# An eleven-stage network on one core: the order of ScalarE's work in the S4 and attention front

## The chip, the cores and the metric

The kernel runs on one core of one Trainium2 chip. The metric is the device time of one execution in microseconds, taken as the median of several runs. A profiled execution leaves a trace of every instruction on TensorE (PE, with its weight loads PEld), VectorE (DVE), ScalarE (ACT), GpSimd (POOL) and of the DMAs that SyncE (SP) and ACT issue.

## The reference

The input is turned into `h` by a state-space layer (an S4-like kernel sum), and then four residual blocks follow. Only the first two parts and what hangs on them matter here:

```python
h = _L0_tok_ref(x, log_dt, log_w_real, w_imag, 512)          # 8 x 256 x 512
h = h + _L0_attn_ref(_layernorm(h), W, b)
h = h + _L0_ffn_ref(_layernorm(h), Wr, Wg, Wu, Wd, Wsg, Wsu, Wsd)   # 8 experts, 2 chosen, and a shared one
h = h + _L1_attn_ref(_layernorm(h), ...)                     # lightning attention
h = h + _L1_ffn_ref(_layernorm(h), ...)                      # quantised FFN

def _L0_attn_ref(x, W, b):
    q, k, v = split(x @ W + b)
    qn, kn = q / norm(q, axis=1), k / norm(k, axis=1)
    return qn * sum(kn * v, axis=1, keepdims=True)
```

The first attention needs the sums over the 256 tokens of a sample of q², k² and k·v, per feature and sample, before any q can be scaled.

## The kernel before, in words

All that the change touches lies in `front_stage` (lines 156 to 935 and the DVE block behind it). Each engine has its own list of instructions, written out in order, and waits on semaphores that other engines raise. An engine that waits holds everything behind it in its list.

**The setup.** DVE works out the parameters of the S4 tables (L947 to L1009), scales C (L1013 to L1015), and makes three pairs of tables out of phases: `wrap(h, q)` (L975, L976) reduces a phase, ACT's `wave(h, q)` (L673) takes its sine in one of two buffers, DVE's `damp(h, q)` (L983) multiplies by the decay. ACT meanwhile makes Tanh and Sin of the parameters (L736 to L738), the exponents (L741, L745), and squares of weight pieces: `norm(j)` (L663) takes a 512 KB piece of the expert weights, squares it with a sum per partition, and issues the load of a later piece into the same buffer. There are 42 such pieces, and the sums are needed in part early (columns of the first nine) and in full only in the stage behind the front. Sixteen of them stand in the setup: five ahead of Tanh, five behind the exponents, and one behind each of six waves. After the setup come the squares of the attention weights (L756, loaded by SP at L351 once C is scaled) and their rounded high parts (L769).

**The loop over pairs.** The 256 features of the state are made in 16 steps of 16; two steps are a pair, i = 0 to 7. For step s DVE multiplies tables into E and G (L1034, L1035, L1039, L1042), PE forms the sums over the state (L484), and ACT copies them into h (`take_h`, L678). After the odd step of a pair PE transposes 256 token columns of h (`turn`, L494). DVE takes mean and variance (`pair_means`, L1050, L1053), ACT the square root (`pair_std`, L682), DVE the reciprocal and the normed values (`pair_norm`, L1058, L1063), ACT the fp16 high part (`pair_high`, L689), DVE the low part (`pair_low`, L1068, inside the next odd step), and SP transposes both by DMA (L371). PE then makes q, k and v of that pair in four groups (`qkv(i, fc)`, 36 matmuls each, L511), in two PSUM buffers that ACT empties (`take_qkv`, L698). ACT squares q and k (`squares`, L705, L706), and POOL adds up the sums (L444 to L451). PE's order in round i is: step 2i, qkv(i-2, 2), qkv(i-2, 3), step 2i+1, turn(i), qkv(i-1, 0), qkv(i-1, 1). DVE's is: step 2i, means and norm of pair i-1, step 2i+1 with the low part of pair i-1 in it. The second half of the tables (waves 1,0 to 1,5 with their wraps and damps) is made in rounds 1 to 3. ACT's order is the body that the change edits: take_h(2i), std and high of pair i-1, waves, then the emptying of q, k, v with norms between.

**The end of the loop.** ACT and DVE split the shared expert's weights into high and low parts (`high_shared` L712, `low` L1119), and DVE makes the last sums (`last_sums`), the roots and the coefficient `coef` (L1180).

**The tiles of h.** For each of 16 tiles of 128 tokens PE transposes h and the scaled q (`turn_h` L538, `turn_q` L548), ACT scales q by `coef` (`scale_q`, L827, two of four feature blocks per tile) and copies h (`copy_h`, L850), DVE adds and norms (L1186 to L1208), ACT takes the root and the high part (L835, L842), and SP stores h, transposes the normed rows and stores them (L382, L386, L387). Ahead of all these SP copies the shared expert's parts, 4352 KB, to their place (L377). `copy_h` of tile n waits for the store of tile n-4.

The later stages (shared expert, routed tiles, lightning attention, FFN) are not edited.

Of the kernel before, what the change touches and what calls it, by code (L numbers as in the profile page):

```python
# [20 lines left out]
B, S, D = 8, 256, 512  # L21
# [134 lines left out]
def front_stage(nc, hS, parts, ones, eps, finv, frs, lg, keep, dram, prm, xri, cst, w_d, b_d, wr_d, wn_d, fw_d, e_d, s_d, id_d, tri_d, triu_d, iota_d, tok_d):  # L156

    x_d, h_d, sh_d, y_d = dram
    gates, pos, kdn, kup, ksi, SW = keep
# [5 lines left out]
    NSTEP, NPAIR = CH // GH, CH // GH // 2  # L165
    NT, TT = T // P, TB // P
    NPC_W = 42
# [129 lines left out]
    def norm_pieces(i):  # L297

        a = (16, 18, 22, 26, 30, 34, 38, 40, 42)
        return range(a[i], a[i + 1]) if i < NPAIR else range(0)  # L300
# [23 lines left out]
    with ExitStack() as ctx:  # L324
# [13 lines left out]
        def _(sp):  # L338
# [38 lines left out]
            sp.dma_start(SW[:], swt[:]).then_inc(s_sc, 16)  # L377
# [275 lines left out]
        def _(act):  # L653
            a = nc.scalar
            def norm_piece(j):

                return (early[:, j % 6], j % 6, j // 6) if j < 16 else (wst[:, j % 2], 6 + j % 2, (j - 16) // 2)

            def norm(j):

                x, b, k = norm_piece(j)
                act.wait_ge(s_nl[b], k * 16 + 16)
                a.activation(x, x, ACT.Square, accum_out=wsq[:, column(j):column(j) + 1]).then_inc(s_nq, 1)  # L663
                after = j + 6 if j < 12 else j + 2
                if (j < 12 or j >= 16) and after < NPC_W:
                    act.wait_ge(s_nq, j + 1)
                    x, b, k = norm_piece(after)
                    act.dma_start(x, wn_d[column(after)]).then_inc(s_nl[b], 16)
# [64 lines left out]
            for j in range(5):  # L733
                norm(j)
# [12 lines left out]
            for j in range(5, 10):  # L747
                norm(j)
            for q in range(6):
                wave(0, q)  # L750
                norm(10 + q)
            act.wait_ge(s_nq, 16)
# [9 lines left out]
            for i in range(NPAIR + 2):  # L762
# [7 lines left out]
                if 1 <= i <= NPAIR:  # L770
                    pair_std(i - 1)
                    pair_high(i - 1)
                if i in (2, 3):
                    wave(1, 2 * i - 2)
                    wave(1, 2 * i - 1)
# [3 lines left out]
                if i >= 2:  # L779
# [7 lines left out]
                    for j in todo[0:1]:  # L787
                        norm(j)
# [12 lines left out]
                for j in todo[1 if i >= 2 else 0:3]:  # L801
                    norm(j)
                if 1 <= i <= NPAIR:
# [48 lines left out]
            scale_q(0, (0, 1, 2, 3))  # L852
            copy_h(0)
            copy_h(1)
            for n in range(NT + 1):
# [6 lines left out]
                if n // 2 + 1 < B and n < NT:  # L862
                    scale_q(n // 2 + 1, (0, 1) if n % 2 == 0 else (2, 3))
# [1283 lines left out]
```

## Time and profile before

| what | value |
|---|---|
| median of 3 runs | 1333.16 us (1331.57 to 1336.24) |
| profiled execution, its own time | 1331.8 us |
| its span | 1330.0 us |
| busy PE / DVE / ACT / POOL | 78% / 59% / 42% / 11% of the span |
| setup, to the first step's sums on PE | 0 to 80 us |
| loop over pairs, to `coef` | 80 to 362 us |
| tiles of h, to the shared expert's first matmul | 362 to 429 us |
| the rest | 429 to 1330 us |

A row of the timeline gives start and duration, engine, line, operation, output and inputs, and in brackets how long the engine had been idle and what ended that. A row of the waits gives the total, the number and the longest. Times are of one execution, in microseconds from the span's start.

### The profile page before, as it was taken

What the parts mean: (1) busy time and instruction counts of PE and PEld (TensorE: products, weight loads), DVE (VectorE), ACT (ScalarE), POOL (GpSimd) and SP (SyncE); (2) the same over time, 40 slices, a digit from 0 to 9 for tenths busy, and PEclk for the clock granted to TensorE, in tenths of its full rate; (3) what the DMA queues carried; (4) which work ended last, traced back from release to release, by engine and by line L of the source; (5) the groups of instructions that cost most, each with busy time, mean ns of one, the idle gap of its engine ahead of it and who ended that gap; (6) DMA issues with size and microseconds to landing.
All of it is one profiled execution on the core that took longest, in us unless ns stands there. A gap on an engine that the chain in (4) does not pass through costs nothing. (4 is left out here: it accounts for less than half of the span.)

```text
span 1330.0 us, 18866 instructions
## 1 busy us (share of the span) xinstructions
PE 1036.9 (78%) x6999; PEld 609.7 (46%) x6999; DVE 785.7 (59%) x1275; ACT 564.0 (42%) x902; POOL 151.3 (11%) x125
## 2 busy tenths in 40 slices
PE   0026568887644988888999999679989989976998
PEld 0026457776533533334555555233635445542443
DVE  6897786774766345762222221286776767376995
ACT  5864555444656565452222223353011111106774
POOL 0000033554100000002111110212020000000000
PEclk9987788888855989899999999898998999997999
DMA  6412223213297665356788786937232221012665
GB/s 254 182 55 80 78 74 89 81 48 104 88 253 210 197 203 194 112 178 157 176 181 183 177 176 136 326 84 245 49 103 56 63 65 51 15 48 52 136 128 129
DMA packets 214983, 173.38 MB, mean 130 GB/s; under 512 B 171312, under 2 KB 171696, under 8 KB 214384
## 3 DMA queue, kind: packets, MB, share of 16 engines
q1 hardware_dynamic: 201728, 126.30, 36.5%
q10 hardware_dynamic: 7488, 27.27, 6.1%
q0 software_dynamic: 5680, 18.62, 5.1%
q8 instruction: 59, 0.97, 0.3%
q14 instruction: 28, 0.23, 0.1%
HBM read 100.78 MB, written 25.95 MB: 95 GB/s over the span
## 5 line engine op out<-in xcount | busy, mean ns | idle before, releaser
L626 PE MATMUL fr_ps<-mo_experts,mo_xT 128*128 x936 | 147.6, 315 | 3.7 <-DMA mo_xT<-mo_xg 3.7
L511 PE MATMUL fr_ps<-at_xT,at_W 128*128 128x256 f16 x1152 | 137.7, 284 | 3.4 <-DMA at_xT<-at_xr 3.0
L511 PEld LDWEIGHTS fr_ps<-at_xT,at_W 128*128 128x128 f16 x1152 | 116.5, 102 | 22.2 <-issue 3.3
L626 PEld LDWEIGHTS fr_ps<-mo_experts,mo_xT 128*128 128x128 f16 x936 | 91.9, 98 | 58.4 <-issue 4.5
L100 PE MATMUL fr_ps<-xn,shared_weights 128*128 128x512 f16 (+1 forms) x432 | 103.4, 399 | 12.2 <-ACT mo_si L889 9.4
L1373 DVE SCALAR_TENSOR_TENSOR mo_sir<-fr_ps,mo_expert_factors,mo_sir 128x352 f32<-128x352 f32 x39 | 22.8, 584 | 151.8 <-PE fr_ps L626 151.8
L484 PE MATMUL fr_ps<-s_G,s_E 128*64 128x64 f32 x1024 | 49.7, 280 | 66.5 <-DVE s_E L1042 66.5
L1764 PE MATMUL li_ps<-li_px,li_W 128*128 128x512 f16 x384 | 88.9, 395 | 8.6 <-ACT li_qk L1568 8.6
L460 POOL DMA_INDIRECT mo_xg<-x_rows,mo_lst x39 | 37.0, 949 | 428.8 <-DVE mo_experts L1119 260.7
L639 PE MATMUL fr_ps<-mo_experts,mo_hT 128*128 (+1 forms) x351 | 82.0, 379 | 0.8 <-DMA mo_hT<-mo_hdr 0.8
L484 PEld LDWEIGHTS fr_ps<-s_G,s_E 128*64 128x64 f32 x1024 | 47.1, 188 | 70.0 <-DVE s_E L1042 68.7
L2033 PE MATMUL ff_pa<-ffn_rounded_weights,ff_xqT 128*128 128x512 bf16 x256 | 63.2, 405 | 19.7 <-DMA ff_xqT<-ff_xq 19.6
L100 PEld LDWEIGHTS fr_ps<-xn,shared_weights 128*128 128x128 f16 (+1 forms) x432 | 44.1, 104 | 68.5 <-issue 18.3
L1710 DVE TENSOR_TENSOR li_pt<-li_ps,li_mask 128x384 f32<-128x384 f32 x128 | 61.7, 550 | 18.1 <-PE li_ps L1787 18.0
L1568 ACT ACTIVATE li_qk<-li_ps,li_bqk,li_product_scales 128x512 f32<-128x512 f32 x32 | 24.8, 776 | 101.6 <-PE li_ps L1764 101.6
L727 ACT ACTIVATE mo_experts<-mo_raw,mo_expert_scales 128x704 f16<-128x704 f32 (+1 forms) x48 | 42.0, 893 | 60.4 <-DMA mo_raw<-in_mo_e 56.4
L1764 PEld LDWEIGHTS li_ps<-li_px,li_W 128*128 128x128 f16 x384 | 38.4, 101 | 59.5 <-issue 18.2
L515 PE MATMUL fr_ps<-at_weight_norms,ones 128*128 128x4 f32 x2 | 0.6, 352 | 79.8 <-ACT at_W L759 79.8
L111 PE MATMUL fr_ps<-shared_weights,mo_hd 128*128 128x512 f16 (+1 forms) x216 | 54.0, 404 | 10.8 <-DVE mo_hd L1339 6.0
L2042 PE MATMUL ff_po<-ffn_rounded_weights,ff_gqT 128*128 128x512 bf16 x256 | 57.7, 379 | 1.9 <-DMA ff_gqT<-ff_gq 1.9
L1812 PE MATMUL li_ps<-li_Wo,li_qk 128*128 128x512 f32 x128 | 56.1, 596 | 1.9 <-ACT li_qk L1583 1.9
L1583 ACT ACTIVATE li_qk<-li_ps 128x256 f32<-128x256 f32 x32 | 12.3, 384 | 106.5 <-PE li_ps L1798 106.5
(326 smaller groups left out, 1913.8 us busy)
## 6 DMA issues: line engine op xcount, KB each, us to landing
mo_wn<-in_mo_wn ACTq DMA_DIRECT2D x26, 512.0 KB, 4.1
mo_raw<-in_mo_e SPq DMA_DIRECT2D x32, 352.0 KB, 3.8
tile_rows<-mo_y SPq DMA_DIRECT2D x39, 256.0 KB, 2.6
ffn_weights<-in_ff_w ACTq DMA_DIRECT2D x16, 512.0 KB, 4.3
li_fw<-in_ff_w SPq DMA_DIRECT2D x32, 256.0 KB, 2.7
mo_raw<-in_mo_e SPq DMA_DIRECT2D x16, 384.0 KB, 3.8
mo_wn_early<-in_mo_wn ACTq DMA_DIRECT2D x10, 512.0 KB, 7.1
shared_weights<-mo_shared_parts SPq DMA_DIRECT2D x1, 4352.0 KB, 17.6
```

The lines of the kernel that those rows point to most:

```text
L100: mm = nc.tensor.matmul(ps[0:rows, m], SW[:, a, f], x[:, b, kc], start=(kc + i == 0), stop=(kc == QD - 1 and i == 2))
L111: mm = nc.tensor.matmul(acc[:, i], hd[0:rows, a, i * P:i * P + P], SW[0:rows, b, f], start=(c + n == 0), stop=(c == 5 and n == 2))
L484: mm = t_.matmul(hp[half:half + 64, w, g // 2], Et[:, w, g, :], Gx[:, w, g], start=(n == 0), stop=(n == 1), skip_group_check=True)
L511: mm = t_.matmul(dst, W[:, m, a, kc, fc * P:fc * P + P], x[:, b, kc], start=(kc + n == 0), stop=(kc == QD - 1 and n == 2), skip_group_chec ...
L626: mm = t_.matmul(bank, xTr[i % 3][:, a, kc], AR[:, bass.ds(e, 1), b, f].squeeze(1), start=(kc + n == 0), stop=(kc == QD - 1 and n == 2))
L639: mm = t_.matmul(ps[:, 2 + i % 2], hT_r[r, i % 3, 3 * a + c], AR[r, bass.ds(e, 1), b, f].squeeze(1), start=(c + n == 0), stop=(c == 2 and ...
L727: a.activation(hi, raw, ACT.Copy, scale=wse[:, m:m + 1]).then_inc(s_hi, 1)
L1710: v.tensor_tensor(pt[:, g % 2, j], sc[:, j, 0:SC], mask[:, fc, j], ALU.mult).then_inc(s_mk[j], 1)
L1764: mm = nc.tensor.matmul(dst, W[:, m, a, kc, fc * P:fc * P + P], x[:, b, kc], start=(kc + n == 0), stop=(kc == QD - 1 and n == 2))
L1812: mm = nc.tensor.matmul(dst, at_[:, kc, i * P:i * P + P], Wo[:, kc], start=(kc == 0), stop=(kc == QD - 1))
L2033: mm = nc.tensor.matmul(pa[:, c], xqT[:, w, q], w1[:, q, c * 512:c * 512 + 512], start=(q == 0), stop=(q == QD - 1))
L2042: mm = nc.tensor.matmul(po[:, w], gqT[:, w, q], w2[:, q], start=(q == 0), stop=(q == FK - 1))
```

## The change

ACT's list and one DMA change place; no arithmetic changes.

- In the loop, `pair_std(i)` and `pair_high(i)` move from round i+1 (behind take_h(2i+2)) into round i, behind take_h(2i+1) and a norm or two. The waves 1,2 to 1,5 move along, from the start of rounds 2 and 3 to rounds 1 and 2, behind the high part.
- Ten norms instead of sixteen stand in the setup: two ahead of Tanh, two behind the exponents, six behind the waves. The six others are done in the loop, which has 2, 4, 4, 4, 4, 4, 5, 5 norms in its rounds (before: 2, 4, 4, 4, 4, 4, 2, 2), two instead of one between the third and the fourth emptying.
- `scale_q` of a sample is done a tile earlier: at tile 0 all four blocks of sample 1, and from then on the last two blocks of the sample two tiles ahead at even tiles, and the first two of the next at odd ones.
- The copy of the shared expert's parts is issued by ACT behind the first `scale_q`, not by SP ahead of the stores.

```diff
     def norm_pieces(i):
-        a = (16, 18, 22, 26, 30, 34, 38, 40, 42)
+        a = (10, 12, 16, 20, 24, 28, 32, 37, 42)
...
             sp.dma_start(iota[:], iota_d).then_inc(s_io, 16)
-            sp.dma_start(SW[:], swt[:]).then_inc(s_sc, 16)
...
-            for j in range(5):
+            for j in range(2):
                 norm(j)
             act.wait_ge(s_dve, N_FR)
...
-            for j in range(5, 10):
+            for j in range(2, 4):
                 norm(j)
             for q in range(6):
                 wave(0, q)
-                norm(10 + q)
+                norm(4 + q)
...
-                if 1 <= i <= NPAIR:
-                    pair_std(i - 1)
-                    pair_high(i - 1)
-                if i in (2, 3):
-                    wave(1, 2 * i - 2)
-                    wave(1, 2 * i - 1)
...
-                    for j in todo[0:1]:
+                    for j in todo[0:2]:
                         norm(j)
                     take_qkv(i - 2, 3)
                     squares(i - 2, 1)
...
-                for j in todo[1 if i >= 2 else 0:3]:
+                for j in todo[2 if i >= 2 else 0:3]:
                     norm(j)
+                if i < NPAIR:
+                    pair_std(i)
+                    pair_high(i)
+                if i in (1, 2):
+                    wave(1, 2 * i)
+                    wave(1, 2 * i + 1)
                 if 1 <= i <= NPAIR:
                     take_qkv(i - 1, 0)
...
             scale_q(0, (0, 1, 2, 3))
+            act.wait_ge(s_lo, NSW)
+            act.dma_start(SW[:], swt[:]).then_inc(s_sc, 16)
             copy_h(0)
...
-                if n // 2 + 1 < B and n < NT:
-                    scale_q(n // 2 + 1, (0, 1) if n % 2 == 0 else (2, 3))
+                c, fcs = (n // 2 + 1, (2, 3)) if n % 2 == 0 else ((n + 3) // 2, (0, 1))
+                if n == 0:
+                    fcs = (0, 1, 2, 3)
+                if c < B and n < NT:
+                    scale_q(c, fcs)
```

## Rows read from the trace of the kernel before

**Rows 1.** Waits of all engines to 430 us: who waited, total, times, longest.
```profile
DVE at_std L1058 <- ACT at_std L682: 60.4, 8, 11.2
PE fr_ps L548 <- ACT up_q L827: 48.7, 8, 13.1
```

**Rows 2.** Timeline of DVE: a step undisturbed, and one whole round at 214 us.
```profile
119.46 1.22 DVE L1034 TENSOR_TENSOR s_E<-s_tab 128x1024 f32<-128x1024 f32 x1
124.12 1.23 DVE L1042 TENSOR_TENSOR s_E<-s_E,s_Ew 128x1024 f32<-128x1024 f32 x1
...
214.88 2.18 DVE L1034 TENSOR_TENSOR s_E<-s_tab 128x1024 f32<-128x1024 f32 x1
...
223.92 1.29 DVE L1050 BATCH_NORM_STATS2 at_stats<-fr_ps 128x6 f32<-128x512 f32 x2
...
233.41 0.17 DVE L1058 RECIPROCAL at_std<-at_std 128x2 f32<-128x2 f32 x1 [7.98 <-ACT at_std L682]
...
235.05 1.24 DVE L1034 TENSOR_TENSOR s_E<-s_tab 128x1024 f32<-128x1024 f32 x1
```

**Rows 3.** Timeline of PE in the same round.
```profile
220.37 9.51 PE L511 MATMUL fr_ps<-at_xT,at_W 128*128 128x256 f16 x72
229.81 2.13 PE L484 MATMUL fr_ps<-s_G,s_E 128*64 128x64 f32 x64
231.88 8.03 PE L511 MATMUL fr_ps<-at_xT,at_W 128*128 128x256 f16 x72
245.30 3.73 PE L484 MATMUL fr_ps<-s_G,s_E 128*64 128x64 f32 x64 [5.39 <-DVE s_E L1042]
```

**Rows 4.** Timeline of ACT in the same round.
```profile
232.54 0.58 ACT L678 ACTIVATE h_features<-fr_ps 128x512 f32<-128x512 f32 x1
233.02 0.28 ACT L682 ACTIVATE at_std<-at_mv,eps 128x2 f32<-128x2 f32 x1
```

**Rows 5.** Timeline of POOL: one of the six additions of a pair.
```profile
235.17 2.25 POOL L449 TENSOR_TENSOR at_sums<-at_sums,at_k 128x512 f32<-128x512 f32 x1
```

**Rows 6.** Timeline of ACT and DVE in the setup.
```profile
21.38 0.42 ACT L736 ACTIVATE s_th<-s_are 128x256 f32<-128x256 f32 x1 [0.41 <-ACT mo_wn_early L663]
...
17.08 0.43 DVE L965 TENSOR_TENSOR s_fr<-s_fr,s_t 128x256 f32<-128x256 f32 x1
50.48 0.75 DVE L975 TENSOR_SCALAR h_features<-s_tab,s_cst 128x1024 f32<-128x1024 f32 x1
58.37 1.23 DVE L983 TENSOR_TENSOR s_tab<-h_features,s_tab 128x1024 f32<-128x1024 f32 x1 [3.95 <-ACT h_features L673]
```

**Rows 7.** Timeline of PE: the odd steps of three pairs.
```profile
186.34 3.46 PE L484 MATMUL fr_ps<-s_G,s_E 128*64 128x64 f32 x64 [11.12 <-DVE s_E L1042]
214.90 3.73 PE L484 MATMUL fr_ps<-s_G,s_E 128*64 128x64 f32 x64 [5.70 <-DVE s_E L1042]
306.49 3.73 PE L484 MATMUL fr_ps<-s_G,s_E 128*64 128x64 f32 x64 [5.39 <-DVE s_E L1042]
```

**Rows 8.** Timelines (PE, DVE, ACT) at the loop's end and among the tiles of h.
```profile
332.65 17.54 PE L511 MATMUL fr_ps<-at_xT,at_W 128*128 128x256 f16 x144 [3.04 <-DMA at_xT<-at_xr]
362.00 0.19 DVE L1180 TENSOR_TENSOR at_coef<-at_coef,at_norms 128x32 f32<-128x32 f32 x1
...
381.31 0.60 ACT L850 ACTIVATE up_h<-fr_ps 128x512 f32<-128x512 f32 x1 [5.50 <-DMA h_rows<-up_h]
393.42 1.97 PE L548 MATMUL fr_ps<-ro_ident,up_q 128*128 128x128 f32 x8 [4.04 <-ACT up_q L827]
401.13 1.97 PE L548 MATMUL fr_ps<-ro_ident,up_q 128*128 128x128 f32 x8 [4.04 <-ACT up_q L827]
428.41 0.68 DVE L1186 TENSOR_TENSOR up_h<-up_h,fr_ps 128x512 f32<-128x512 f32 x1
```

**Rows 9.** Busy time by stage, one round: PE, PEld, DVE, ACT, POOL (instructions), PEclk, DMA share, GB/s.
```profile
245.00:276.00 31.00, 24.63 (x290) 21.39 (x292) 22.66 (x21) 14.99 (x29) 15.41 (x9) 0.83 0.31 86
```

**Rows 10.** DMA issues from 362 to 432 us: KB each, median us to landing.
```profile
shared_weights<-mo_shared_parts SPq DMA_DIRECT2D x1, 4352.0 KB, 17.6
```

More of the change, by code:

```diff
@@ L655, in norm_piece @@
             def norm_piece(j):
-                return (early[:, j % 6], j % 6, j // 6) if j < 16 else (wst[:, j % 2], 6 + j % 2, (j - 16) // 2)
+                return (early[:, j % 6], j % 6, j // 6) if j < 10 else (wst[:, j % 2], 6 + j % 2, (j - 10) // 2)
             def norm(j):
@@ L663, in norm @@
                 a.activation(x, x, ACT.Square, accum_out=wsq[:, column(j):column(j) + 1]).then_inc(s_nq, 1)
-                after = j + 6 if j < 12 else j + 2
-                if (j < 12 or j >= 16) and after < NPC_W:
+                after = j + 6 if j < 6 else j + 2
+                if (j < 6 or j >= 10) and after < NPC_W:
                     act.wait_ge(s_nq, j + 1)
@@ L750, in _ @@
                 wave(0, q)
-                norm(10 + q)
-            act.wait_ge(s_nq, 16)
+                norm(4 + q)
+            act.wait_ge(s_nq, 10)
             for m in range(3):
```

## The prediction, made before the result was known

> **What bounds the kernel now.** The chain on the page follows the last 10% of the span only, and no line of it is edited, so I began with the list of waits over the first 430 us and looked for a wait that ends on ScalarE's list. There are two: VectorE waits 60.4 us for the square root of a pair, eight times, and PE waits 48.7 us for scaled q [rows 1]. Then I laid the timelines of DVE, PE and ACT of one round side by side. A round lasts 30.4 us, from one odd step on PE, 214.90 [rows 7], to the next, 245.30 [rows 3]. The reader is to see a ring in which one engine works at a time. DVE has the mean and variance of the pair ready at 225.43 (L1050 begins at 223.92, 1.51 us with L1053), then idles 7.98 us [rows 2]. The root it waits for is a 0.28 us instruction, at 233.02, because it stands behind the copy of the next even step, which ends there [rows 4]; that copy waits for PE's even step, at 229.81, which waits for two groups of qkv, 9.51 us [rows 3]. Only then come norm, low part and the odd step on DVE, 233.41 to 245.25, while PE has run out at 239.91 and idles 5.39 us [rows 2, 3]. Neither engine is full: PE works 25.0 us of 30.4, DVE 22.4 (the stage view has 24.6 and 22.7 for the next round [rows 9]).
>
> Before the loop the chain is ACT's list too: DVE's parameters are done at 17.51, but ACT still squares weights and begins Tanh at 21.38; DVE waits 3.95 us, until 58.37, for the first wave, though its phase (L975 at 50.48 for 0.75, then L976, 1.2) is ready at 52.5 [rows 6]. Behind the loop the 16 tiles of h run at 7.7 us for two (393.42 to 401.13), with PE idle 4.04 us in each for q, and one hole in which `copy_h` waits 5.50 us for a store [rows 8].
>
> **Part 1, the setup.** Three norms fewer ahead of Tanh: ACT needs two pieces, done before 17.5, so Tanh begins at about 17.55, not 21.38: -3.8 us. All that follows on ACT (48 table fills) and on DVE moves along, DVE's first phase from 50.48 to 46.65. Three norms fewer behind the exponents bring ACT to the wave in time, so DVE's second phase (two phases are 3.9 us) ends first, and L983 begins at 50.55 instead of 58.37 [rows 6]: -7.8 us in all. From there each wave with one norm behind it takes ACT 2.6 us and each wrap and damp 3.2 us on DVE, as now, so DVE sets the pace. The attention weights are issued 3.8 us earlier and needed 7.8 us earlier; if they are not there, only 3.8 is left, which is the lower bound. I take 7.8: fewer norm loads share the DMA engines with them.
>
> **Part 2, the first four pairs.** Times here are on the old clock, without the 7.8. The root of pair i now stands in round i, so it waits for DVE's next even step and for ACT's norms ahead of it, and no longer for PE. In pair 0 ACT has done its norms at 96.5 and DVE the variance at 101.4. In pairs 1 and 2 the waves lie between the high part and the first emptying of q, k, v, and they hold it: a wave waits for DVE's norm, a damp and a phase, the second for another 3.2 us. Walking pair 1, ACT empties qkv(0, 0) only at 135.9, and PE, out of PSUM, idles some 11 us. Then 1.4 us of emptying, two groups at 4.0 us and the odd step: I get the next odd step 5 us earlier than now. In pair 2 the same walk ends emptying at 163.5, two groups at 171.5: 14.8 us earlier than 186.34. Pair 3 has no waves; its step is at 194.6 instead of 214.90 [rows 7]: -20.3.
>
> **Part 3, the steady rounds.** Now the root follows the variance at once, so DVE hardly waits, and the question is whose own work is longest. DVE: a step undisturbed is 119.46 to 125.35, 5.9 us [rows 2], two are 11.8; means 1.5, reciprocal and norm 1.65, low parts 1.2: 16.15. Beside POOL's additions a DVE product takes 2.18 instead of 1.22 [rows 2] and POOL's addition 2.25 [rows 5]. In the round shown this costs DVE 6.2 us: 3.1 in the even step (214.88 to 223.88 is 9.0 instead of 5.9) and 3.1 in the odd one. The two POOL bursts of a round last some 8 us each; in the shorter round nearly all of both fall on DVE's products, 6.9 us. With 0.6 for the root's hand-over and 0.6 for others DVE's round is 24.3 us. PE: with step 3.73, copy and turn 1.74, qkv 9.51, step 2.13 and qkv 8.03 it is 25.1 as now [rows 3, 7], and with the faster values of the same row kinds (step 2.13, qkv 8.03) 22.1. The granted clock falls where PE has idled, and PE will idle less, so I take the lower. ACT has 15.0 us a round now [rows 9], some 19 with the issues and waits of its norms. So DVE sets the pace at 24.3, with 22.4 (PE alone, POOL falling into holes) and 27.5 (DVE beside POOL all the time, PE at its slow values) as bounds. Three rounds bring the last odd step to 194.6 + 72.9 = 267.5 instead of 306.49 [rows 7]: -39.0 in parts 2 and 3, bounds -29 and -45. The added norms of rounds 6 and 7, 1.6 us each, lie in ACT's slack of 5 us; were it gone, they would cost 10.
>
> **Part 4, the end of the loop.** From the last odd step to `coef` (362.19) it is now 55.7 us [rows 7, 8]. The root of pair 7 now comes right behind its turn, so the 3.04 us in which PE waits for the transposed pair go; the first qkv group need not start on an idle PE, about 2 us; the squares then end ACT's list near 38.9 us and DVE's two last sums, five and three low parts end near 48.1: -7.6. DVE waits there for several engines, so I take -7, bounds -3 and -8.
>
> **Part 5, the tiles of h.** The 4352 KB copy takes 17.6 us [rows 10] and stands ahead of the first store in SP's queue; that store is what ACT waits for at 381.31 [rows 8]. On ACT's queue the stores need not stand behind it. And q a tile earlier takes PE out of the ring; then DVE's own work of 2.8 us a tile is left, 5.6 for two instead of 7.7. But the DMAs stay: about 13 MB (that copy, 12 stores of 256 KB, 10 tiles turned and stored) must pass before the store that frees the last `copy_h`; at the 253 GB/s of that copy (4352 KB in 17.6 us [rows 10]) this is 51 us behind its new issue near 365, so the last copy comes near 416 and the last addition near 418, not 428.41 [rows 8]: -11. Without any DMA bound it would be at 410, -18; were the transposes' small packets to wait for the big copy's, only the four last pairs of tiles gain about 1 us each: -4. The added ACT issue is about 0.5 us and hidden, since PE's first transposes of q end later than `copy_h`. The Trainium skill's page "DMA: Bandwidth & Descriptors", section "Issuing engines are not separate DMA queues", speaks against this part: DMAs of SP and ACT run on the same 16 engines and interleave, and another issuer saves only issue time. Read strictly, the move is worth nothing and the part would be about -8, the total 3 us higher. The row of `copy_h` shows a store held up for its place in the queue, not for bandwidth, so I keep -11.
>
> **The sum.** 7.8 + 39.0 + 7 + 11 = 64.8. Against the profiled execution, 1331.8 (span 1330.0), that is 1267.0; the median of the runs lies 1.4 above that execution, so 1268.4, and I say 1268. The stages behind 429 us start from semaphores of this front and hold nothing of the change.
>
> **The rivals.**
> A. *The forecast*: DVE sets the round at about 24.3. Range of its own 1255 to 1283, the parts' bounds taken half way.
> B. *The wait only moves to DVE's products or to PSUM*: POOL's bursts stretch every product, ACT, held by the root, empties q, k, v late, and a round stays at 27.5 or 28. Then parts 2 and 3 give 28, part 4 gives 4, part 5 gives 5: 7.8 + 37 = 45, 1288. For it: the waves in pairs 1 and 2 do hold ACT, and POOL is busy 15.4 us of 31 already [rows 9]. Against: without waves the first emptying comes 12 us behind the odd step's E, and PE needs that buffer at 14.
> C. *All that DVE waits for is gone*: rounds at 22.4 and tiles at 2.8 us: 7.8 + 45 + 8 + 18 = 79, 1254.
> D. *The change doesn't do what it says*: the root still comes late, since ACT's norms and emptyings ahead of it are not done when the variance is. Rounds stay at 30, and only setup and tiles gain: 19, 1314. Against: in the round shown ACT has idle gaps and the variance waits 7.6 us.
> E. *Slower*: PE at its lower clock through the whole loop. The granted clock of a steady round is 0.83 [rows 9], that is 2.4 GHz for most of it and 1.2 for some; a 72-matmul stretch takes 8.03 at the best and would take 16.1 at half, a round 2 x 16.1 + 7.5 + 1.8 = 41.5. Over seven rounds that is 78 us more than now, and with 19 saved elsewhere the time is about 1392. It decides from a round of some 33 us upward. Against: PE idles less in every round than now.
>
> **How the numbers follow.** A 0.66, B 0.18, C 0.09, D 0.03, E 0.02; within 0.3% (about what a measurement of this kernel can tell from no change) 0.02. Leaving out D, E, no change and the far halves of B and C, the range is 1252 to 1292. Faster 0.96, same 0.02, slower 0.02.
>
> **What would show it.** Right: the root's wait on DVE under 10 us in all; odd steps on PE 24 us apart in pairs 4 to 7; DVE's L983 first at about 50.6; a pause of PE near 11 us in rounds 1 and 2, ended by ACT's at_v; tiles of h at 3 us each with no idle PE for up_q; the store of the first tile landing within 5 us. Wrong: rounds of 28 with PE waiting for ACT (B), DMA waits of `copy_h` all along the tiles, or a wait of L756 for the attention weights (part 1 at 3.8).

## The result and the profile after

The changed kernel takes 1275.14 us (median of 4 runs, 1264.65 to 1279.65) against 1332.37 for the kernel before on the same chip: ratio 0.9562, 95% interval 0.9532 to 0.9593, so 57 us less. The forecast was 1268, with 1252 to 1292 as range. The profiled execution took 1273.21 us, its span is 1271.4.

| part of the span | forecast | before to after | measured |
|---|---|---|---|
| setup, to the first step on PE | -7.8 | 80.27 to 72.61 | -7.7 |
| loop, to the last odd step | -39.0 | 306.49 to 263.38, less the setup | -35.4 |
| loop end, to `coef` | -7 | 55.7 to 50.2 | -5.5 |
| tiles of h, to the last addition | -11 | 66.9 to 54.2 | -12.7 |
| all later stages | 0 | 900.9 to 903.6 | +2.7 |
| span | -64.8 | 1330.0 to 1271.4 | -58.6 |

Lines of the changed kernel are one lower for ACT and PE (L483 is the step, L493 the turn, L510 qkv, L677 `take_h`, L681 the root, L697 the emptying, L826 `scale_q`, L849 `copy_h`) and four higher for DVE.

First its list of waits to 430 us, the answer to [rows 1] (who waited, total, times, longest):

```profile
PE fr_ps L547 <- ACT up_q L826: 36.3, 8, 13.8
...
PE fr_ps L483 <- DVE s_E L1046: 17.1, 3, 7.0
...
PE fr_ps L510 <- ACT at_v L697: 14.9, 5, 11.2
...
PE fr_ps L493 <- ACT h_features L677: 12.8, 8, 2.4
...
DVE at_std L1062 <- ACT at_std L681: 5.5, 8, 2.1
```

DVE's wait for the root fell from 60.4 to 5.5 us. What is late instead is PE: 14.9 us for a bank that ACT has not emptied, and, a wait that is easily overlooked, eight times 1.6 us for `take_h` of the odd step. The waits for scaled q are still long, but DVE is now the busy engine of the tiles and they cost little.

The timelines of ACT and DVE in the setup, the answer to [rows 6]; ACT idled before Tanh, and the first damp comes 7.65 us earlier:

```profile
17.59 0.42 ACT L735 ACTIVATE s_th<-s_are 128x256 f32<-128x256 f32 x1 [8.35 <-DVE s_fr L969]
...
50.72 1.23 DVE L987 TENSOR_TENSOR s_tab<-h_features,s_tab 128x1024 f32<-128x1024 f32 x1
```

The timeline of PE, the answer to [rows 3, 7]: the pause in the round of pair 1, then a whole steady round, then the last odd step:

```profile
129.31 10.54 PE L510 MATMUL fr_ps<-at_xT,at_W 128*128 128x256 f16 x72 [11.17 <-ACT at_v L697]
139.78 2.13 PE L483 MATMUL fr_ps<-s_G,s_E 128*64 128x64 f32 x64
...
165.42 2.13 PE L483 MATMUL fr_ps<-s_G,s_E 128*64 128x64 f32 x64
...
214.72 2.13 PE L483 MATMUL fr_ps<-s_G,s_E 128*64 128x64 f32 x64
218.63 0.71 PE L493 MATMUL fr_ps<-ro_ident,h_features 64*128 64x64 f32 x16 [1.78 <-ACT h_features L677]
219.28 9.70 PE L510 MATMUL fr_ps<-at_xT,at_W 128*128 128x256 f16 x72
228.91 2.13 PE L483 MATMUL fr_ps<-s_G,s_E 128*64 128x64 f32 x64
230.97 8.04 PE L510 MATMUL fr_ps<-at_xT,at_W 128*128 128x256 f16 x72
238.94 2.13 PE L483 MATMUL fr_ps<-s_G,s_E 128*64 128x64 f32 x64
...
263.38 2.13 PE L483 MATMUL fr_ps<-s_G,s_E 128*64 128x64 f32 x64
```

A round takes 24.2 us, nearly the forecast 24.3. But read the rows: the only idle time of PE in it is the 1.78 us ahead of the turn, which ends on ACT's copy, and the sum 2.13 + 1.78 + 0.71 + 9.70 + 2.13 + 8.04 is 24.5 (rows overlap by some hundredths). No step of PE in it waits for DVE. So PE's own work and this one wait make the round, and the number looked right for a reason that was not the prediction's; DVE has 22.78 us of work in it too, so that only e5 and e9 below tell the two apart. The first product behind the gap takes 9.70 us instead of 8.04. The busy times by stretch (length; PE, PEld, DVE, ACT, POOL; granted clock; DMA share; GB/s) show why, the clock being lower right behind the gap:

```profile
216.90:219.30 2.40, 0.67 (x17) 0.61 (x18) 2.04 (x2) 2.36 (x4) 1.13 (x1) 1.00 0.55 193
219.30:222.50 3.20, 3.20 (x20) 2.39 (x19) 2.59 (x7) 0.68 (x4) 3.20 (x3) 0.58 0.48 157
222.50:226.00 3.50, 3.50 (x31) 2.97 (x30) 3.50 (x4) 2.10 (x5) 1.28 (x2) 0.90 0.03 11
226.00:229.00 3.00, 3.00 (x30) 2.51 (x29) 3.00 (x4) 1.60 (x4) 0.00 (x0) 1.00 0.42 77
```

Last the tiles of h, the answer to [rows 8], in the timelines of DVE and ACT:

```profile
313.38 0.19 DVE L1184 TENSOR_TENSOR at_coef<-at_coef,at_norms 128x32 f32<-128x32 f32 x1
...
332.60 0.60 ACT L849 ACTIVATE up_h<-fr_ps 128x512 f32<-128x512 f32 x1 [6.25 <-DMA h_rows<-up_h]
...
367.11 0.68 DVE L1190 TENSOR_TENSOR up_h<-up_h,fr_ps 128x512 f32<-128x512 f32 x1
```

Two tiles take 5.55 us behind the hole, not 7.7. The hole itself, ACT waiting for the first tile's store, is still there (6.25 us, before 5.50), though the big copy left SP's queue. The copy takes 18.2 us, the answer to [rows 10]:

```profile
shared_weights<-mo_shared_parts ACTq DMA_DIRECT2D x1, 4352.0 KB, 18.2
```

### The profile page after: what moved, and what is told of

Same layout as the page of the kernel before. It is cut to its first block and busy times, and to the rows that moved or that the text cites. A ratio compares the mean times of both kernels' runs of the same rounds, so it can differ in the third digit from the quotient of the medians.

```text
span 1271.4 us, 18866 instructions
## 1 busy us (share of the span) xinstructions
PE 1023.3 (80%) x6999; PEld 597.5 (47%) x6999; DVE 782.4 (62%) x1275; ACT 563.1 (44%) x902; POOL 152.6 (12%) x125
## 5 line engine op out<-in xcount | busy, mean ns | idle before, releaser
L625 PE MATMUL fr_ps<-mo_experts,mo_xT 128*128 x936 | 147.6, 315 | 3.8 <-DMA mo_xT<-mo_xg 3.8
L510 PE MATMUL fr_ps<-at_xT,at_W 128*128 128x256 f16 x1152 | 137.5, 284 | 14.9 <-ACT at_v L697 14.9
L510 PEld LDWEIGHTS fr_ps<-at_xT,at_W 128*128 128x128 f16 x1152 | 116.1, 102 | 33.8 <-ACT at_v L697 15.2
L111 PE MATMUL fr_ps<-shared_weights,mo_hd 128*128 128x512 f16 (+1 forms) x216 | 50.9, 386 | 10.3 <-ACT mo_sums L873 5.5
L1512 POOL DMA_INDIRECT li_y<-tile_rows,places x32 | 30.4, 950 | 229.0 <-DVE h_tokens L1604 131.6
L483 PE MATMUL fr_ps<-s_G,s_E 128*64 128x64 f32 x1024 | 40.5, 247 | 17.1 <-DVE s_E L1046 17.1
## 6 DMA issues: line engine op xcount, KB each, us to landing
shared_weights<-mo_shared_parts ACTq DMA_DIRECT2D x1, 4352.0 KB, 18.2
```

The source lines that it names most:

```text
L111: mm = nc.tensor.matmul(acc[:, i], hd[0:rows, a, i * P:i * P + P], SW[0:rows, b, f], start=(c + n == 0), stop=(c == 5 and n == 2))
L483: mm = t_.matmul(hp[half:half + 64, w, g // 2], Et[:, w, g, :], Gx[:, w, g], start=(n == 0), stop=(n == 1), skip_group_check=True)
L510: mm = t_.matmul(dst, W[:, m, a, kc, fc * P:fc * P + P], x[:, b, kc], start=(kc + n == 0), stop=(kc == QD - 1 and n == 2), skip_group_chec ...
L625: mm = t_.matmul(bank, xTr[i % 3][:, a, kc], AR[:, bass.ds(e, 1), b, f].squeeze(1), start=(kc + n == 0), stop=(kc == QD - 1 and n == 2))
```

## The experiments

All numbers of the next table but the last two columns are from the profiled execution: odd steps of pairs 2, 3 and 7 on PE, a steady round (of pairs 6 to 7), end of `coef`, end of the last addition. Each ratio is taken against the kernel before, measured beside that run at 1331 to 1332.4 us.

| kernel | odd steps 5, 7, 15 | round | `coef` | last add | time | ratio, interval |
|---|---|---|---|---|---|---|
| before | 150.3, 186.3, 306.5 | 30.6 | 362.2 | 429.1 | 1332.4 | 1 |
| after | 139.8, 165.4, 263.4 | 24.4 | 313.6 | 367.8 | 1275.1 | 0.956 (0.953 to 0.959) |
| e1, loop part alone | 147.6, 177.1, 265.2 | 22.0 | 312.8 | 380.2 | 1284.1 | 0.962 (0.958 to 0.966) |
| e2, norms alone | 143.3, 177.2, 294.6 | 29.0 | 349.8 | 417.2 | 1318.8 | 0.989 (0.985 to 0.992) |
| e3, copy alone | 151.0, 185.2, 306.1 | 30.7 | 361.9 | 428.5 | 1333.7 | 1.001 (0.999 to 1.003) |
| e4, scaled q alone | 149.8, 183.7, 303.8 | 30.6 | 359.5 | 414.2 | 1321.9 | 0.992 (0.989 to 0.994) |
| e9, after, one norm | 139.1, 168.6, 256.7 | 22.0 | 305.7 | 359.8 | 1267.2 | 0.952 (0.949 to 0.955) |
| e13, e1 with two norms | 147.1, 174.2, 266.5 | 22.6 | 314.1 | 380.9 | 1285.8 | 0.965 (0.960 to 0.970), two runs |
| e5, POOL cut | 139.8, 165.5, 259.9 | 24.5 | 309.6 | 363.7 | 1269.8 | one run |
| e6, `take_h` first | 139.6, 172.8, 263.1 | 22.6 | 318.3 | 372.5 | 1277.7 | 0.961 (0.957 to 0.965) |
| e8, waves late | 134.8, 165.1, 264.0 | 24.5 | 314.0 | 368.2 | 1275.4 | 0.958 (0.952 to 0.963) |
| e11, one norm, waves apart | 136.8, 161.8, 258.5 | 22.0 | 309.1 | 363.5 | 1267.3 | 0.951 (0.948 to 0.953) |
| e10, copy in eight | 139.8, 165.4, 263.4 | 24.4 | 313.1 | 367.7 | 1273.4 | 0.956 (0.953 to 0.959) |
| e12, one norm, copy later | 140.4, 169.0, 258.1 | 22.0 | 307.1 | 355.0 | 1272.2 | 0.955 (0.953 to 0.958) |

### The parts of the change one at a time

**e1** moves the root, the high parts and the waves, and nothing else:

```diff
-                if 1 <= i <= NPAIR:
-                    pair_std(i - 1)
-                    pair_high(i - 1)
...
+                if i < NPAIR:
+                    pair_std(i)
+                    pair_high(i)
...
```

> The kernel before with one part of the change alone: root, high parts and waves are moved right behind the step that completes the pair; norms, the scaling of q and the copy of the shared table stand as before. Theory A (the root's wait was the loop's cost, and the norms were only beside it): rounds of 24 to 25 us instead of 30.4, the last odd step of PE about 35 us earlier than 306.49, the last add of the tiles about 40 us earlier than 429.1 (the loop end gains some 5 more), whole time about 1292. Rival (the norms that are still in rounds in larger number keep ACT late, so that the move alone gains under half): last odd step less than 18 us earlier, whole time above 1310.

Measured: the last odd step 41.3 us earlier, `coef` 49.4. That is more than theory A asked for. Its list of waits has DVE's one for the root at 7.1 us:

```profile
DVE at_std L1058 <- ACT at_std L682: 7.1, 8, 2.3
```

The surprise is the round: 22.0 us, 2.4 less than in the kernel with the whole change. Something else in the change costs the loop time. So the part alone reaches `coef` at 312.8, before the changed kernel (313.6), with a setup that is 8.6 us later.

**e2** takes the norms' part alone (`norm_pieces` and the loops of `norm` in the diff above).

> The kernel before with the norms alone re-ordered (10 instead of 16 ahead of the loop, the other six in its rounds). Theory A: the first damp on DVE starts 7.6 us earlier, and so does the first step of PE (from 80.3 to about 72.6); the six norms that now lie in rounds are hidden in ACT's waits, so the last odd step comes 7 to 8 us earlier (about 299) and the whole time is about 1325. Rival (ACT carries the rounds): the loop gives 3 to 6 us of it back, and the last odd step comes 2 to 5 us earlier, whole time 1327 to 1330.

Measured: the first damp at 50.80, PE's first step at 72.7, as theory A has it. The last odd step comes 11.9 us earlier, 4.3 more than the setup gives. From the first step to the last odd one the three kernels with the old loop and old norms take 226.2, 225.6 and 224.0 us (before, e3, e4), this one 221.9: about half of the 4.3 lies outside their spread. Of the twelve products that show 72 matmuls in one stretch one was slow here (9.96 us), against four, three and four of 9.4 to 9.8 us in before, e3 and e4; that would be the size of it, but it was not tested. The wait for the root stays:

```profile
DVE at_std L1058 <- ACT at_std L682: 55.0, 8, 10.8
```

**e3** is the copy's move alone (the two lines of SP and ACT in the diff).

> The kernel before with the one copy of the shared table alone moved from SP's queue to ACT's. Theory after the result (the store of the first tile shares the DMA engines with the copy whichever queue issues it): the landing of the first tile's store stays at 14 us, ACT still waits about 6 us for it, whole time within 2 us of the kernel before. Theory of the prediction (the store was queued behind the copy on SP's queue): the store lands within 5 us, the wait for it goes, the last add of the tiles comes 3 to 5 us earlier.

Measured: no difference, with the first store as late as ever. In ACT's timeline:

```profile
380.77 0.60 ACT L849 ACTIVATE up_h<-fr_ps 128x512 f32<-128x512 f32 x1 [5.29 <-DMA h_rows<-up_h]
```

The store was not held by its place in SP's queue.

**e4** is `scale_q` alone.

> The kernel before with the scaling of q alone put two tiles ahead. Theory after the result (PE's wait for ACT's scaled q was the tiles' cost, and the DVE's chain of 2.8 us a tile the bound behind it): the stretch from the coefficients (362.2) to the last add (429.1) shrinks by 11 to 13 us, whole time about 1320. Theory of the prediction (the DMA engines bound the tiles): it shrinks by 7 us or less with the copy left on SP's queue, whole time 1325 or more.

Measured: from `coef` to the last addition 54.7 us instead of 66.9, so -12.2, with the copy still on SP's queue and the hole at 6.71 us (ACT's timeline):

```profile
378.98 0.60 ACT L850 ACTIVATE up_h<-fr_ps 128x512 f32<-128x512 f32 x1 [6.71 <-DMA h_rows<-up_h]
```

So nearly the whole gain of the tiles, 12.7 in the changed kernel, is `scale_q`. The four parts by themselves sum to -47.9 - 13.1 + 1.8 - 10.0 = -69 us against -57 together: two of them disturb each other, and by the rounds these are the loop part and the norms.

### What bounds a steady round

**e9** puts one of the two norms ahead of `take_h(2i+1)` behind it:

```diff
-                    for j in todo[0:2]:
+                    for j in todo[0:1]:
                         norm(j)
                     take_qkv(i - 2, 3)
                     squares(i - 2, 1)
...
-                for j in todo[2 if i >= 2 else 0:3]:
+                for j in todo[1 if i >= 2 else 0:3]:
```

> The kernel after with one norm instead of two ahead of the copy that frees the odd step's features (the second norm goes behind it), all else as after. Theory G (PE bounds the rounds, and its gap ahead of the turn decides them: 1.78 us with two norms ahead, 1.23 us with one; behind the longer gap the granted clock drops and the first product of qkv takes 9.70 instead of 8.03 us): rounds of 22.0 instead of 24.4 us, the gap 1.23 us, no product over 8.1 us, clock 1.00 in the round; with six such rounds the last odd step comes some 10 to 15 us earlier than 263.4, whole time near 1262. Rival D, the prediction's own (DVE bounds the rounds): rounds stay at 24.2 to 24.6 us.

Measured: rounds of 22.0 us, to the tenth. PE's timeline and the busy times of that round:

```profile
212.64 2.13 PE L483 MATMUL fr_ps<-s_G,s_E 128*64 128x64 f32 x64
216.01 0.71 PE L493 MATMUL fr_ps<-ro_ident,h_features 64*128 64x64 f32 x16 [1.23 <-ACT h_features L677]
216.65 8.04 PE L510 MATMUL fr_ps<-at_xT,at_W 128*128 128x256 f16 x72
```

```profile
202.60:224.60 22.00, 20.77 (x289) 18.47 (x288) 21.39 (x20) 15.03 (x31) 15.35 (x8) 1.00 0.43 121
```

PE's work, 20.77, and its gap, 1.23, are the 22.00. DVE has 21.39 us of work and is the next bound by 0.6 us. ACT's timeline shows how the norm reaches PE, in the kernel after and then in e9:

```profile
213.82 1.06 ACT L662 ACTIVATE mo_wn<-mo_wn 128x1024 f32<-128x1024 f32 x1 [0.41 <-ACT mo_wn L662]
...
215.38 0.56 ACT L697 ACTIVATE at_q<-fr_ps,at_b,at_product_scales 128x256 f32<-128x256 f32 x1 [0.41 <-ACT mo_wn L662]
```

```profile
212.75 0.56 ACT L697 ACTIVATE at_q<-fr_ps,at_b,at_product_scales 128x256 f32<-128x256 f32 x1 [1.42 <-PE fr_ps L510]
```

In the kernel after, the second norm holds ACT, and the emptying of the fourth group begins 0.66 us behind PE's odd step (214.72); in e9 ACT waits for PE there and begins 0.11 us behind it (212.64). `take_h` follows 2.62 us later in both. The last odd step gained 6.7 us, where theory G said 10 to 15 (and a time near 1262, measured 1267.2): the round of pair 3 became 3.9 us longer, since PE waits 4.59 us there for an emptying instead of 1.36, and the product behind takes 10.88 us instead of 8.04.

**e13** is the same step in the other direction: e1 with `todo[0:2]`.

> The kernel before with the loop part of the change alone, as in the run of that name, but with two norms instead of one ahead of the copy that frees the odd step's features: the one line of the norms' part that touches the steady rounds. Theory G (the second norm ahead of the copy is what makes the changed kernel's rounds 24.4 us, by a longer gap of PE and the lower clock behind it): rounds go from 22.0 to 24.4 us, PE's gap from 1.23 to 1.78 us, the clock in the round from 1.00 to 0.93. Rival (the number of loads in flight or the smaller number of norms left in the last rounds makes the difference): rounds stay at 22.0 to 22.6 us.

Measured: the gap went to 1.79 us, as theory G has it, but the clock stayed at 1.00, and the rounds are 22.6 us, in the rival's band and not at 24.4. They are 20.81 + 1.79:

```profile
225.27 0.71 PE L494 MATMUL fr_ps<-ro_ident,h_features 64*128 64x64 f32 x16 [1.79 <-ACT h_features L678]
225.91 8.03 PE L511 MATMUL fr_ps<-at_xT,at_W 128*128 128x256 f16 x72
```

```profile
221.30:243.90 22.60, 20.81 (x290) 18.49 (x288) 22.00 (x21) 14.92 (x30) 16.18 (x9) 1.00 0.45 119
```

So the second norm is worth 0.56 us a round by the gap, and so far theory G holds. The other 1.7 are the clock, and the gap's length alone does not decide that. Of the rival's two causes the number of norms does not explain it either: in the rounds of pairs 4 and 5 e13 has four norms, as the kernel after has, and the product behind the turn took 8.03 us in both, against 9.70 twice in the kernel after. The loads in flight were not looked at. In the traces with the root moved (e10, whose loop repeats that of after, left out), products behind gaps of 1.36 to 2.5 us took 9.5 to 9.7 us in 9 of 26 cases and 8.03 in the rest (after: 4 of 7; e5: 3 of 6; e8: 2 of 4; e13: none of 6), while behind gaps of 1.24 or less in their steady rounds none was slow. What picks the slow ones was not found.

**e5** cuts POOL's sums to one column, so that they no longer slow DVE's products:

```diff
...
-                    g.tensor_tensor(acc3[:, 0, f], acc3[:, 0, f], q2[:, half], ALU.add)
+                    g.tensor_tensor(acc3[:, 0, f, 0:1], acc3[:, 0, f, 0:1], q21, ALU.add)
...
```

> The kernel after with GpSimd's sums cut to one column of each tile (the sums of q squared, k squared and k times v are left out but for that column), which takes away the time in which GpSimd's and DVE's operations run beside each other and slow each other. Theory G (PE bounds the rounds): DVE's products take 1.22 us throughout, DVE's busy time in a round falls from 23 to about 17 us, the rounds stay at 24.2 to 24.6 us with PE's gap of 1.8 us. Rival D (DVE bounds them, by the products that GpSimd slows): rounds fall to 22 us or less.

Measured: DVE's work in a round falls from 22.78 to 16.02 us and the round stays at 24.2, with PE's gap at 1.79 to 2.06 us. Compare the two rows, the kernel after and then e5:

```profile
214.70:238.90 24.20, 22.42 (x289) 19.35 (x288) 22.78 (x21) 14.68 (x30) 14.63 (x9) 0.93 0.41 109
```

```profile
211.20:235.40 24.20, 22.41 (x289) 19.34 (x288) 16.02 (x19) 14.69 (x30) 4.67 (x8) 0.93 0.48 109
```

That settles it for the last rounds: DVE was not the pace. In the two rounds before (steps 7 to 11) e5 takes 23.2 and 22.6 us against 24.7 and 24.6. In the first of them DVE still weighs: the variance of pair 3 is ready at 172.35 instead of 177.94, and a wait of PE of 1.48 us for an emptying, held behind the root, is gone. In the second it is the clock: the product behind the turn took 8.04 us instead of 9.70.

**e6** puts the norms and the squares behind `take_h(2i+1)`:

```diff
-                    for j in todo[0:2]:
-                        norm(j)
                     take_qkv(i - 2, 3)
-                    squares(i - 2, 1)
...
                     take_h(2 * i + 1)
+                    if i >= 2:
+                        squares(i - 2, 1)
...
-                for j in todo[2 if i >= 2 else 0:3]:
+                for j in todo[0:3]:
```

> The kernel after with no norm and no squares ahead of the copy that frees the odd step's features (both go behind it). Theory G: PE's gap ahead of the turn falls from 1.78 to 0.7 us or less, the clock stays at 1.00 and rounds are 21.4 to 22.0 us, where DVE (21.4 us of work in a round) is the next bound; last odd step 12 to 17 us earlier than 263.4. Rival D (DVE bounds the rounds at 24.3): rounds stay at 24 us or more.

Measured: the gap falls to 0.69 us and the rounds to 22.2 us (the last 22.6), clock 1.00, near what theory G says; but there is a second gap of 0.63 us (PE waits for ACT's emptying, which now stands behind more work), the round of pair 3 is 33.2 us, the loop end 55.2 instead of 50.2. The last odd step is where it was, not 12 to 17 us earlier, and in all nothing is gained. ACT's 15 us of work a round are not the limit; where each piece stands is.

### The pauses in the rounds of pairs 1 and 2

**e8** puts the two waves of a round behind its squares:

```diff
-                if i in (1, 2):
-                    wave(1, 2 * i)
-                    wave(1, 2 * i + 1)
...
                     squares(i - 1, 0)
+                if i in (1, 2):
+                    wave(1, 2 * i)
+                    wave(1, 2 * i + 1)
```

> The kernel after with the waves of the second pair of rounds (the sines of the table for the second half) issued behind the squares of the round instead of ahead of its first products. Theory A (the 11 us pause of PE in the round of pair 1 is ACT standing in the waves, which wait for phases that DVE makes late, and it is on the path): the pause falls under 2 us and the odd step of pair 2 (139.8) comes 5 to 8 us earlier, the last one (263.4) too. Rival (the pause only covers a wait of DVE's next steps for those waves): PE's pause moves behind the products, the odd step of pair 3 (165.4) and all later come within 1.5 us of where they are.

Measured: the pause of 11.2 us falls to 2.46, and odd step 5 comes 4.9 us earlier; but PE then waits for DVE's products, and odd step 7 is where it was (165.1), 15 too. The rival won. PE's timeline:

```profile
134.84 3.38 PE L483 MATMUL fr_ps<-s_G,s_E 128*64 128x64 f32 x64 [4.38 <-DVE s_E L1046]
...
165.06 3.74 PE L483 MATMUL fr_ps<-s_G,s_E 128*64 128x64 f32 x64 [7.44 <-DVE s_E L1046]
```

**e11** is e9 with only the second wave moved, behind ACT's first emptying:

```diff
                 if i in (1, 2):
                     wave(1, 2 * i)
-                    wave(1, 2 * i + 1)
                 if 1 <= i <= NPAIR:
                     take_qkv(i - 1, 0)
+                if i in (1, 2):
+                    wave(1, 2 * i + 1)
+                if 1 <= i <= NPAIR:
```

> The kernel after with one norm instead of two ahead of the copy that frees the odd step's features (as in the run with that edit alone) and, in the rounds of pairs 1 and 2, the second wave put behind ACT's copies of the first product instead of ahead of them. Theory A (PE's pauses there, 11.2 to 11.7 and 4.6 us, are ACT standing in the second wave, whose phases DVE finishes 3.2 us behind those of the first, while the bank of the first product waits to be copied out): each pause is 3 us shorter, the odd steps of pairs 2 and 3 come 3 and 5 to 6 us earlier than with the one norm alone (139.1 and 168.6), the last one near 250 instead of 256.6, whole time near 1261. Rival (DVE's next products, which want the second wave, decide): the pauses move to PE's wait for the steps, the odd steps come within 1.5 us of 139.1 and 168.6.

Measured: the pauses shrink (11.7 to 6.2 and 4.6 to 2.1 us), odd steps 5 and 7 come 2.3 and 6.8 us earlier than in e9, about as theory A has it, and then all is given back: the last odd step is at 258.5, e9 has 256.7. PE and ACT in the round that follows:

```profile
177.16 2.13 PE L483 MATMUL fr_ps<-s_G,s_E 128*64 128x64 f32 x64 [2.71 <-DVE s_E L1048]
182.90 9.70 PE L510 MATMUL fr_ps<-at_xT,at_W 128*128 128x256 f16 x72 [3.61 <-ACT at_v L697]
```

```profile
178.69 0.29 ACT L681 ACTIVATE at_std<-at_mv,eps 128x2 f32<-128x2 f32 x1 [8.70 <-DVE at_mv L1059]
```

DVE's products of step 8 end at 177.1 in e11 and at 176.7 in e9: in these rounds it has the phases and damps besides, and POOL's additions slow it, so it is DVE that sets the date. PE comes early and waits 2.71 us, then again because ACT stands in the root (8.70 us) ahead of an emptying. So its next product begins at 182.90, in e9 at 182.68, and here it takes 9.70 us, in e9 8.04: these are the 1.9 us by which e11 ends its loop later. In this round DVE is the bound; PE becomes it from pair 4 on.

### The hole among the tiles

**e10** cuts the copy into eight and spreads them over the tiles:

```diff
-            act.dma_start(SW[:], swt[:]).then_inc(s_sc, 16)
...
+                if n % 3 and n < 12:
+                    k = 2 * n // 3
+                    w = slice(k * (SHW // 8), k * (SHW // 8) + SHW // 8)
+                    act.dma_start(SW[:, :, w], swt[:, :, w]).then_inc(s_sc, 16)
```

> The kernel after with the one copy of the shared table (4.5 MB) cut into eight copies of its columns, issued by ACT behind the tiles 1, 2, 4, 5, 7, 8, 10 and 11. Theory C (the first tile's store waits for room on the DMA engines that the one copy fills, and the hole of 6.25 us in ACT and 6.23 us in DVE is that): the first store lands within 5 us of its issue, the hole goes, and the stretch from the coefficients (313.4) to the last add (367.8) shrinks from 54.4 us by 4 to 6 us; whole time near 1270. Rival (the tiles' own stores and loads fill the engines, and pieces of the copy beside each tile only spread the same wait): the stretch shrinks by less than 2 us or grows.

Measured: 54.6 us from `coef` to the last addition, nothing gained, as the rival has it. The first store lands after 2.0 us, the hole behind tile 3 is gone, and the same time comes back in three waits (list of waits, 313 to 368 us):

```profile
ACT up_h L849 <- DMA h_rows<-up_h: 5.8, 3, 4.0
```

**e12** is e9 with the copy taken out of the tiles: six copies, one for each chunk of the shared experts, the first behind tile 12, the rest behind the last tile, and PE waiting for each chunk by itself.

```diff
-            act.dma_start(SW[:], swt[:]).then_inc(s_sc, 16)
...
+                if n == 12:
+                    copy_shared(0)
+            for c in range(1, 6):
+                copy_shared(c)
```

> The kernel with one norm instead of two ahead of the copy that frees the odd step's features (as in the run with that edit alone, whose tiles take the same 54.4 us as those of the kernel after), and with the 4.5 MB copy of the shared table taken out of the tiles: six copies, one for each chunk of the shared experts, the first behind tile 12, the others behind the last tile, each with a wait of its own on PE. Theory C2 (what the DMA engines move, 15 MB in 55 us at a share of 0.9 to 1.1, bounds the tiles, and the copy is 4.5 MB of it): the stretch from the coefficients to the last add falls from 54.4 to 46 to 49 us, DVE's adds come every 2.8 us throughout, the DMA share falls under 1.0, the shared experts start 5 to 8 us earlier; whole time near 1261. Rival (the tiles' own chain over DVE and ACT bounds them): the stretch falls by under 2 us, whole time within 3 us of 1267.

Measured: 47.9 us from `coef` to the last addition, e9 54.2. The additions come every 2.77 us, DVE's own work for a tile, and no store is waited for. So theory C2 holds: what the DMA engines move bounds the tiles, and the copy is the part that makes the hole. But the whole time is not better than e9's, nor near 1261. The copy only changed its victim; the shared stage starts 4.9 us earlier than in e9 and the routed tiles behind it 6.1 us later (PE's and ACT's timelines):

```profile
367.44 7.04 PE L100 MATMUL fr_ps<-xn,shared_weights 128*128 128x512 f16 x24 [3.31 <-DMA shared_weights<-mo_shared_parts]
```

```profile
379.06 1.06 ACT L895 ACTIVATE ffn_weights<-ffn_weights 128x1024 f32<-128x1024 f32 x1 [13.61 <-DMA ffn_weights<-in_ff_w]
```

ACT stands 13.6 us for a load that it issued behind the copies and that takes 15.5 us to land, where e9's first takes 5.75, and the shared experts' hidden values wait behind it.

## Why the prediction was right or wrong

**Part 1** was right in size and mechanism (-7.7 for -7.8; Tanh at 17.59 for 17.55, the damp at 50.72 for 50.55), and the attention weights were there in time.

**Part 2** was right in mechanism and 3 us too large: for the odd steps of pairs 2, 3 and 4, without the setup, -2.9, -13.3 and -17.1 were measured for -5, -14.8 and -20.3. The pause of PE in the round of pair 1, "some 11 us", is 11.17 us and is ended by `at_v`; the sign named such a pause in round 2 as well, and there it is 1.36 us. The term that was mis-sized is "two groups at 4.0 us": behind such a pause the product took 10.54 us, not 8.0, and the next, behind the 1.78 us gap, 9.70. The walk took the undisturbed value where the trace of before had shown 9.51 behind pauses [rows 3].

**Part 3** gave the right period by the wrong step. It says "DVE sets the pace at 24.3", with PE at 22.1. e5 shows that DVE is not it in the last rounds, and e9 that the same DVE work fits into 22.0 us. The step that failed is PE's: the copy and turn were taken as now, 1.74, and "PE will idle less, so I take the lower" values. With two norms ahead of `take_h(2i+1)` the gap alone is 1.78, and the slow clock behind it cost 1.66 more. DVE's own sum was close for the changed kernel: 23.05 us of work were forecast and 22.78 measured, of them 6.8 by POOL's slowing (e5 has 16.02) for 6.9, and 1.4 idle for 1.2. But that is no pace: the same products take 21.39 us in e9, and with 16.02 in e5 the round stays. That PE's chain, at 24.2, came out where DVE's sum had put the round is chance.

Where the prediction says "the added norms of rounds 6 and 7 lie in ACT's slack", it looked at the number of norms and not at the place: the norm that was added ahead of `take_h(2i+1)` in each round of pair 2 and later cost 0.56 us of gap in the steady rounds, and more where the clock fell. ACT's slack, 9 us a round, is not where PE waits.

**Part 4** is -5.5 for -7, and what is missing are norms again, which the prediction had put at nothing. e1 and e13, whose last round has two norms instead of five, take 47.6 us, -8.1, with one or two of them ahead of `take_h` alike; in the loop they differ from the changed kernel by the norms alone, and PE makes all four groups in one stretch. In the changed kernel one of the norms behind the turn waits 3.00 us for its load, ahead of an emptying, and PE waits for ACT twice (ACT, then PE in the kernel after; last PE in e1):

```profile
277.84 1.06 ACT L662 ACTIVATE mo_wn<-mo_wn 128x1024 f32<-128x1024 f32 x1 [3.00 <-DMA mo_wn<-in_mo_wn]
```

```profile
280.41 4.10 PE L510 MATMUL fr_ps<-at_xT,at_W 128*128 128x256 f16 x36 [0.50 <-ACT at_v L697]
284.93 15.88 PE L510 MATMUL fr_ps<-at_xT,at_W 128*128 128x256 f16 x144 [0.42 <-ACT at_v L697]
```

```profile
269.17 31.61 PE L511 MATMUL fr_ps<-at_xT,at_W 128*128 128x256 f16 x288
```

So the norms of the last round cost 2.6 us of the loop end (50.2 against 47.6). In e9 it takes 49.0.

**Part 5** is -12.7 for -11. Its reading of the store was wrong: "a store held up for its place in the queue, not for bandwidth". e3 and e4 show that the move of the copy gave nothing and that the hole stays on either queue. The rule that the prediction quoted against itself, the Trainium skill's page "DMA: Bandwidth & Descriptors", section "Issuing engines are not separate DMA queues", says that DMAs of different issuers share the same engines; the runs agree (1.001, 0.999 to 1.003). The price that hung on it, 3 us less, did not come, since `scale_q` alone was worth 12.2 and not 8. The signs it named split the same way: the tiles run at 2.8 us each, but the store lands no earlier, and PE does idle for scaled q (2 us for two tiles), which costs nothing beside DVE's work. What the prediction says of bandwidth was right: the DMAs bound the tiles near 54 us (e10, e12), and without that bound it named -18, where e12 has 66.9 - 47.9 = 19.

**The rest.** The later stages, forecast as unchanged, took 2.7 us more in the profile. From the last addition to the end the thirteen profiles with these stages unedited lie between 899 and 907 us, so this is within what one execution differs from another; no cause is to be looked for in the change. The miss of 7.1 us against the median is then 3.6 in the loop, 0.1 in the setup, 1.5 at the loop's end, -1.7 in the tiles, 2.7 of that spread, and 0.9 by which the median lies higher above the profiled execution than was assumed. The runs of the changed kernel spread over 15 us (e9: 7). That some of its rounds are at the slow clock and others not would do that, but it was only seen in single profiles and is not shown.

**A better version.** e9 and e11 take 0.952 and 0.951 of the time before; each against the kernel before measured beside it. e9 is the change with one norm moved behind `take_h`, 8 us below the kernel after by the medians; the intervals overlap a little (e11's and that of the kernel after only touch). The profiles show where the gain lies: rounds of 22.0 against 24.4 us, and a last odd step 6.7 us earlier.

## What to carry to other kernels

When a wait of 60 us is removed, walk the engine that was idle in it through the new round with the waits of its own that are left, however short: here a norm of 1.6 us (its square, sum and issue) placed ahead of one copy lengthened the round, though its engine was idle a third of the time. Parts that are each worth something alone can disturb each other, so run the parts alone as well as together. A transfer that is moved to another queue or cut up takes its time from whatever else is on the DMA engines: of the three places tried for the copy (e3, e10, e12) none made the whole time shorter.

## What the runs showed of the hardware

- In the traces with the root moved, a product of 72 matmuls behind gaps of TensorE of 1.36 to 2.5 us took 8.03 us in 17 cases and 9.5 to 9.7 in 9, with the granted clock, in the one shown, at 0.58 and then 0.90 for the first 6.7 us; the same gap of 1.78 or 1.79 us stands in both groups. Behind 1.23 us in their steady rounds it was always 8.03 or 8.04. In the kernel before, where 5.39 us of idle time stand ahead of the odd step, the product behind the turn took 9.51 to 9.75 us in three rounds, with 0.69 us ahead of the turn.
- A 256 KB store issued 4.30 to 4.65 us behind a 4352 KB copy took 14.3 us to land behind a copy on its own queue (kernel before; 14.7 in e4) and 14.3 behind one that another engine had issued (kernel after; 14.1 in e3), 0.5 to 1.1 us behind the copy's own landing each time. Where no copy had been issued ahead of it (e10, e12) it took 2.0 us.
